# First attention: when TensorE adds the negated maxima of a group of scores

## The diff under test

TensorE adds the maxima of group m at the end of group m, behind the group's projection and its products with the values, in place of right behind the scores of group m+1. For group 7 nothing moves. No engine gets or loses an instruction; the three PSUM buffers and the waits of the other engines stay as they are.

```diff
                             pe.wait_ge(QD_ready, it + 1)
                             pe.wait_ge(KM_ready, it + 1)
                         scores(it, a, m)
-                        if m:
-                            lower(it, m - 1)
                     if m == 0 and live(1):
...
                     if live(-1):
                         for j in parts.get(m, ()):
                             weigh(it - 1, s, j)
-                    if m == 7 and live(0):
-                        lower(it, NM - 1)
+                    if live(0):
+                        lower(it, m)
             over_tiles(pe, body, 0, 3)
```

## The computation

```python
q = _pointwise(Wq, bq, x)
k = _pointwise(Wk, bk, cond)
v = _pointwise(Wv, bv, cond)
...
dots = jnp.einsum('bhdt,bhdtw->bhtw', qh, k_win) * scale
attn = jax.nn.softmax(dots, axis=-1)
out = jnp.einsum('bhtw,bhdtw->bhdt', attn, v_win)
...
return _pointwise(Wo, bo, out)
```

## The kernel as it stood

| what | value |
| --- | --- |
| time, median of 3 | 1000.86 us |
| the profiled execution: its time, its span | 1003.16 us, 1001.4 us |
| busy in the whole span: PE, DVE, ACT, POOL | 831.4, 725.2, 596.1, 171.6 us |
| from 198 to 218 us, in the first attention: PE, DVE, ACT busy | 19.19, 15.66, 16.32 of 20 us |
| granted clock there | 1.00 |
| scores of group 0 start in one tile and in the next | 269.96 and 288.78 us |
| addition of the maxima (L508), first and last start | 71.0 and 360.5 us |

### Its profile

How to read it: one execution, slowest core, us unless ns; L and a number is a source line. 1 busy time by engine, 2 the same in 40 slices (tenths; PEclk the granted TensorE clock), 3 DMA queues, 4 the chain that set the end, 5 groups by cost and what they waited for, 6 DMA issues and landing times. The chain is left out here.

```text
span 1001.4 us, 18177 instructions
## 1 busy us (share of the span) xinstructions
PE 831.4 (83%) x6485; PEld 615.7 (61%) x6500; DVE 725.2 (72%) x1338; ACT 596.1 (60%) x1143; POOL 171.6 (17%) x165
## 2 busy tenths in 40 slices
PE   1468999999999971999995899999999999559940
PEld 0256766766766750555552777787787887448830
DVE  6567777777777777799986577777777776464468
ACT  0975788788788764888884365465555556422210
POOL 5024243243243230000001110010010010000006
PEclk9879999999999985999998799999999999779975
DMA  8600000000000001400000000000000230000004
GB/s 307 222 11 12 22 12 12 21 10 10 21 10 11 2 1 46 84 1 0 0 1 10 22 11 23 11 10 21 11 10 10 49 75 1 1 1 0 0 1 168
DMA packets 20142, 31.42 MB, mean 31 GB/s; under 512 B 5185, under 2 KB 6337, under 8 KB 20097
## 3 DMA queue, kind: packets, MB, share of 16 engines
q1 hardware_dynamic: 19600, 30.76, 10.3%
q10 hardware_dynamic: 336, 0.07, 0.0%
q0 software_dynamic: 160, 0.00, 0.0%
HBM read 26.63 MB, written 4.19 MB: 31 GB/s over the span
## 5 line engine op out<-in xcount | busy, mean ns | idle before, releaser
L678 DVE TENSOR_REDUCE a_nmax<-a_pM 128x8 fp32r<-128x384 f32 x128 | 70.3, 549 | 72.2 <-PE a_pM L501 69.9
L480 POOL TENSOR_TENSOR a_VM<-a_vT,ones 32x544 f32<-32x544 f32 x64 | 87.2, 1362 | 179.0 <-DVE a_vT L717 175.4
L499 PE MATMUL a_pM<-a_KM,a_QD 128*128 128x192 f32 x512 | 114.5, 346 | 1.9 <-PEq L89 1.1
L524 PEld LDWEIGHTS a_pY<-a_ET,a_VM 128*64 128x64 f32 x2176 | 74.1, 141 | 47.7 <-issue 37.5
L499 PEld LDWEIGHTS a_pM<-a_KM,a_QD 128*128 128x128 f32 x512 | 82.5, 190 | 15.6 <-issue 9.0
L575 ACT ACTIVATE a_E<-a_pM 128x384 f32<-128x384 f32 x128 | 62.8, 491 | 43.7 <-PE a_pM L508 42.7
L524 PE MATMUL a_pY<-a_ET,a_VM 128*64 128x48 f32 (+2 forms) x2176 | 87.0, 228 | 0.6 <-ACT a_yraw L600 0.6
L1178 PE MATMUL a_pE<-a_QT,a_KB 128*128 128x256 f32 x256 | 82.2, 403 | 0.5 <-DVE a_nmaxT L1367 0.5
L686 DVE STREAM_TRANSPOSE a_ET<-a_E 128x1024 f32<-128x1024 f32 x64 | 78.2, 1224 | 0.0
L1371 DVE RECIPROCAL a_rec<-a_den 128x512 f32<-128x512 f32 x16 | 53.6, 3353 | 32.9 <-ACT a_den L1300 32.9
L1164 POOL TENSOR_TENSOR x<-x,a_gbo 128x512 f32 (+1 forms) x16 | 25.0, 1564 | 249.9 <-DVE a_xn L1343 247.4
(11 more groups left out here) (301 smaller groups left out, 1905.2 us busy)
## 6 DMA issues: line engine op xcount, KB each, us to landing
a_ctx<-in_ctx SPq DMA_DIRECT2D x32, 256.0 KB
x<-in_x SPq DMA_DIRECT2D x4, 1024.0 KB, 9.4
out<-x SPq DMA_DIRECT2D x16, 256.0 KB, 2.0
w_raw_down<-in_L_ffn_w_down SPq DMA_DIRECT2D x4, 688.0 KB, 14.1
w_raw_gate<-in_L_ffn_w_gate SPq DMA_DIRECT2D x1, 2560.0 KB, 18.9
w_raw_up<-in_L_ffn_w_up SPq DMA_DIRECT2D x1, 2560.0 KB, 17.4
f_codes<-in_L_ffn_codes SPq DMA_DIRECT2D x4, 512.0 KB, 8.5
a_wq_in<-in_L_xattn_Wq SPq DMA_DIRECT2D x1, 1024.0 KB, 5.7
```

The source lines that it names most:

```text
L480: pool.tensor_tensor(VM[rows, a, :, :, 0, n, :], vT[rows, :, :, :], ones, ALU.mult).then_inc(spread, 1)
L499: pe.matmul(p[:, i, :, :], QD[:, a, t, :, :].rearrange("p n t -> p (n t)"), KM[:, a, :, TB * t:TB * t + W0], start=(i == 0), stop=False, s ...
L524: mm = pe.matmul(pY[a][r // 2][rows, lo:hi], VM[:, a, j, r, :, :, :].rearrange("p e n d -> p (e n d)"), ET[:, r, at:at + hi - lo], start=( ...
L678: dve.tensor_reduce(nmax[:, m, :], pM[m % NBM][:, :, :, :].rearrange("p i r c -> p (i r) c"), AX.X, ALU.max, negate=True).then_inc(maxed, 1)
```

## Timing with the edit

Change in run time: +0.61%.

The kernel takes 1007.98 us after the change (median of 10 runs, 1005.75 to 1009.15) against 1002.28 us before (10 runs). The measured ratio is 1.0061, 95% interval 1.0047 to 1.0076 (the two medians alone give 1.0057). It is slower by about 6 us. The profiled execution of after took 1008.23 us, with a span of 1006.4 us.

What follows compares the result with a forecast made beforehand. TensorE was taken to bound the changed stretch; 12 steady tiles gain 2.4 us, the first three and the last lose about 0.8, 0.7, 1.2 and 1.0, net +1.3 us. Forecast 1001.8 us, range 997.5 to 1007.

Steps and rivals of the forecast that it cites:

- The first three tiles and the last ... lose about 0.8, 0.7, 1.2 and 1.0 us.: Tiles 0, 1, 2 and the last: lacking the steady tile's slack or value products, they lose these times.
- The steady tile: Each of 12 middle tiles: slack outweighs later additions of maxima, -0.2 us per tile, -2.4 us in all.
- group 1 loses 0.9 us: Steady tile, group 1: maxima ready only at 273.94, so the addition holds up the next scores, about 0.9 us lost.
- groups 2, 5 and 6 lose 0.13 each: Steady tile: maxima end 0.93 us after the mask's product starts, mask and value products fill some 0.8; about 0.13 lost each.
- the slack at the key projection and at the value projection: Steady tile: about 0.85 us empty at the key projection absorbs groups 1 and 2; about 0.4 before the value projection goes.
- 0.26 - 0.4: Steady tile: groups 5 and 6 lose about 0.13 each, against the value projection's wait and gap of about 0.4 us.
- The rival: VectorE handoff costs some 0.3 us more in three or four groups per tile; 1008 us; slower by over 0.3%: 0.31.
- the net +1.3 us: Whole kernel: steady tiles' -2.4 us plus losses of the first three tiles and the last; no change that can be told.

## Looking back

### Why the prediction was wrong

The forecast was 1001.8 us, no change that can be told, with a range up to 1007. Measured were 1007.98 us, 0.61% slower (interval 0.47% to 0.76%).

**The main cause is the first tile at half clock.** With no products with the values to run between the scores and the addition of their maxima, TensorE waits 0.65 us for VectorE in group after group of tile 0, and 2.55 us in group 4, where VectorE copies ones for 4.3 us ahead of the maxima. Behind that long wait the clock fell from 2.4 to 1.2 GHz and stayed there for about 10 us, against 3.4 us before the change. Tile 0 went from 16.6 to 23.3 us; with the old order and a start at the low clock, as the changed kernel had it, it took 18.1 us. The timed runs bear this out: the granted clock over the whole kernel averaged 0.930 in the ten runs of the change, 0.932 in the ten with the old order in tile 0, and 0.933 both in the ten with tile 0's waits filled and in 27 of the kernel before. As an estimate, 2 x (1 - clock) x span, that is some 142 us at 1.2 GHz in a run, against 135, 134 and 133. With the old order kept in tile 0 alone the ratio to the kernel before was 1.0004; with the new order in tile 0 alone it was 1.0058; with the change and filler products in tile 0's waits, which left the order alone and held the clock at 1.00, it was 1.0012. Filling took back some 0.5% of 0.61%. With only the 2.55 us wait filled, the clock stayed at 1.00 and the ratio was 1.0028.

**The step that failed: "The first three tiles and the last ... lose about 0.8, 0.7, 1.2 and 1.0 us."** The first of these numbers, the loss of tile 0, was 0.8 where the traces show 5.2 us at a like start and 6.7 between the two profiled executions. It reckoned tile 0 at full clock, though the trace of before already shows a fall there: a value projection of 1.52 us in place of about 1.1, a window at 0.50. The changed order lost 4.3 us by its fall (23.34 us against 19.05 with only the long wait filled), and the old order 0.55 us by its own (18.14 against 17.59): 3.7 us more by the clock. Another 1.5 us are the serial handoffs themselves (19.05 against 17.59 us, both with the long wait filled). Together they are the 5.2 us (23.34 - 18.14). These figures come from single executions, and not all from one chip; the steady tiles of like order agree within 0.04 us among them. The other 1.5 us of the 6.7 (18.14 - 16.62) are no cost of the change: the profiled execution of before began tile 0 at the high clock. So even without the fall the forecast of 0.8 was low by half. Tiles 1 and 2 were forecast too dear: they lost 0.1 and 0.2 us (17.29 against 17.21 us, 17.30 against 17.13), not 0.7 and 1.2. The last tile was near: 1.4 us in place of 1.0.

The Trainium skill, "TensorE: Matmul & The Clock Gate", section "HAM oscillation — how this bites in real kernels", describes a kernel in which TensorE waits for data behind each short burst and starts the next one at 1.2 GHz, over and over. The traces here agree in kind, with the waits for another engine in place of a transfer: behind the wait of 2.55 us the pairs of scores took 1.28 and then 1.49 us, and 0.81 us with that wait filled. It happened once in the kernel's first tile here, not over and over.

**The steady tile was right in its size and nearly in its parts.** The forecast was 0.2 us less per tile: group 1 loses 0.9 us, groups 2, 5 and 6 lose 0.13 each, and the slack at the key projection and at the value projection pays for them. Measured: 18.60 us in place of 18.82; group 5 takes 1.90 us in place of 1.77; the key projection starts 9.63 us into the tile before and after. Groups 0 and 1, from scores to scores, grew by 0.22 and 0.73 us (1.67 to 1.89, 1.68 to 2.41). The terms that the forecast wrote down give 0.26 - 0.4, or -0.14 us, and the matching stretch, up to the value projection, became 0.11 us shorter; the other 0.11 us came behind the value projection, which no term named, so that the total of -0.2 was hit partly by luck. Over tiles 3 to 14 this gave 2.3 us back.

**The rival was right on the side and nearly on the time (1008 us), but not in its reason.** It had a handoff from VectorE that costs 0.3 us more than the rows show, in three or four groups of every tile. The handoff cost what the rows show: from the mask's product to the addition 0.98 us (288.03 to 289.01), where the rows of before gave 0.93 to the end of the maxima.

**The sum, and what stays open.** At a like start of tile 0: clock 3.7, handoffs in tile 0 1.5, tiles 1 and 2 0.25, steady tiles -2.3, last tile 1.4, together about 4.5 us. Against the profiled execution of before, with its better start, it is 6.0 us. The timed medians differ by 5.7 us (interval 4.7 to 7.6 us, from 0.47% and 0.76% of 1002.28), between the two; how often the kernel before begins tile 0 at the high clock isn't shown. The profiled executions differ by 5.1 us (1008.23 - 1003.16): the last addition of the maxima came 6.4 us later (366.93 against 360.51), and what follows it was 1.4 us shorter. That is no effect of the change: in the eight kernels with a trace, what follows took 638.2 to 640.9 us, and both ends of this range belong to the old order.

The forecast also doesn't follow from its own sum: 1000.86 us and the net +1.3 us give 1002.2, not 1001.8. That is small beside the miss.

Filling every wait of tile 0 gave 1.0012 (1.0001 to 1.0024) and filling only the long one 1.0028 (1.0015 to 1.0041), on two chips; the intervals overlap, and the traces reach the last addition at 362.36 and 362.40 us, so no difference between them is shown. The clock by stage is known for one execution of each kernel only; for the timed runs there is the mean of the whole kernel.

### What to carry to other kernels

When a waiting step is moved forward in a pipelined loop, price the filling tile apart from the steady one: there the work that covers the handoff is missing. And price it at the clock its own rows show: a stretch of the engine with idle time that already has one fall to half clock can have it drawn out by waits that are each well under a microsecond. If the steady part gains, as here 2.3 us, the old order can be kept in the first iteration alone; here that removed the loss, though the gain left over was too small to be measured, as the last tile still lost 1.4 us. Keeping the old order in the last tile too was not run.

### What the runs showed of the hardware

Waits of 0.65 us in every 1.89 us did not bring a high clock down: with the long wait filled, TensorE was busy 4.05 of 6 us from 72 to 78 us and the granted clock was 1.00 there, and 1.00 from 82 to 92 us. The same waits held a low clock low: in the plain change it was 0.50 from 84 to 92 us, with TensorE busy 6.70 of 8 us; with two of them filled it was back at 87.4 us. The Trainium skill, "TensorE: Matmul & The Clock Gate", section "A second HAM failure mode: psum-queue depth-cycling", has short idle times between groups of matmuls as enough to make the clock go up and down. In tile 0 of this kernel the short waits alone did not do it; they only drew out a fall that a long wait had brought, and for this kernel the measurement decides.

Behind one wait of 2.14 to 2.61 us the granted clock fell from 1.00 to 0.50: all five traces with such a wait left unfilled in tile 0 show it, and the three with the wait filled do not. The low spell then lasted 3.4 us in the three kernels where the groups behind it kept the old order or were filled, and 10.2 us in the two with the waits of 0.65 us.

More work on TensorE can shorten a kernel: 34 products whose results are dropped made the changed kernel faster by 0.5%, as they stood where it waited and its clock stayed at 1.00 from 78 to 92 us. In the old order, whose clock came back after 3.4 us by itself, filling its long wait gave nothing that can be measured (ratio 0.9994, 0.9981 to 1.0008).
